# Shorter eigenvector and tridiagonal dependency chains, with unused identity products on TensorE in the eigenvector stage

**Trace summary.** How to read it: one execution, slowest core, us unless ns; L and a number is a source line. 1 busy time by engine, 2 the same in 40 slices (tenths; PEclk the granted TensorE clock), 3 DMA queues, 4 the chain that set the end, 5 groups by cost and what they waited for, 6 DMA issues and landing times.

```text
span 1510.0 us, 22169 instructions
## 1 busy us (share of the span) xinstructions
PE 1105.1 (73%) x5407; PEld 673.1 (45%) x5407; DVE 1023.0 (68%) x4055; ACT 743.4 (49%) x2047; POOL 306.4 (20%) x1038
## 2 busy tenths in 40 slices
PE   3777777777542340158788568999999999479997
PEld 2444555555421130145453356444454444346665
DVE  7777887777779999855676744444434353757876
ACT  2444444444342436024466457775545554367775
POOL 4045555555346551000000000000011030000000
PEclk9999999999999995569998689999999999589999
DMA  5000000000110000000000000000000000000001
GB/s 143 1 1 1 1 1 1 1 2 1 22 31 1 1 0 1 1 0 0 0 0 0 0 0 0 0 0 0 1 0 0 0 1 0 0 8 21 28 21 36
DMA packets 16657, 12.33 MB, mean 8 GB/s; under 512 B 665, under 2 KB 14530, under 8 KB 16578
## 3 DMA queue, kind: packets, MB, share of 16 engines
q1 hardware_dynamic: 16578, 11.49, 2.7%
HBM read 7.23 MB, written 4.19 MB: 8 GB/s over the span
## 4 chain that ended last, share of the span: by engine, by line
PE 53%; DVE 32%; issue 6%; ACT 6%; DMA 1%; DVEq 1%; ACTq 0%; POOL 0%; POOLq 0%
PE P L1370 31%; PE P L704 10%; DVE scal L337 2%; ACT arena L656 2%; DVE arena L467 2%; PE P L1512 2%; DVE arena L521 2%; DVE arena L523 2%; DVE bst_all L922 1%; DVE arena L472 1%; DVE bcol L366 1%; ACT hb L1177 1%; DVE arena L465 1%; PE P L1505 1%; DVE arena L343 1%
## 5 line engine op out<-in xcount | busy, mean ns | idle before, releaser
L1370 PE MATMUL P<-arena,WT 128*128 (+2 forms) x792 | 329.0, 579 | 3.9 <-ACT L1263 2.9
L1370 PEld LDWEIGHTS P<-arena,WT 128*128 128x128 f32 x792 | 151.9, 192 | 181.0 <-issue 167.1
L704 PE MATMUL P<-arena 1*128 1x127 f32 (+62 forms) x504 | 163.0, 431 | 80.8 <-ACT arena L656 57.4
L1276 ACT ACTIVATE arena<-P,bl 128x512 f32<-128x512 f32 (+1 forms) x252 | 153.5, 636 | 139.0 <-PE P L1370 131.6
L704 PEld LDWEIGHTS P<-arena 1*128 1x128 f32 x504 | 124.1, 306 | 132.7 <-DVE arena L347 109.3
L911 POOL COPY arena<-arena 128x512 f32<-128x512 f32 x16 | 21.2, 1366 | 647.0 <-DVE arena L1101 555.2
L1090 DVE TENSOR_TENSOR arena<-arena 128x512 f32<-128x512 f32 (+1 forms) x36 | 22.0, 610 | 137.5 <-ACT arena L1276 137.5
L648 ACT ACTIVATE arena<-arena 1x127 f32<-1x127 f32 (+62 forms) x126 | 32.2, 256 | 154.9 <-DVE arena L358 144.6
L1177 ACT ACTIVATE hb<-xN,nmr,rsd 128x128 f32 (+1 forms) x192 | 78.6, 482 | 55.8 <-PE P L1370 46.9
L197 POOL TENSOR_SCALAR lf<-lf 1x1 f32<-1x1 f32 x210 | 86.1, 410 | 21.9
L704 PE MATMUL P<-arena,Ib 128*128 128x46 bf16 (+1 forms) x318 | 35.5, 273 | 64.0 <-ACT arena L678 63.4
(11 more groups left out here) (497 smaller groups left out, 2514.3 us busy)
## 6 DMA issues: line engine op xcount, KB each, us to landing
out_dram<-xN SPq DMA_DIRECT2D x16, 256.0 KB, 2.3
Wn<-in_L_gnn_Wih_dram SPq DMA_DIRECT2D x4, 256.0 KB, 2.9
Wn<-in_L_gnn_Whh_dram SPq DMA_DIRECT2D x4, 256.0 KB, 2.9
Wqkv<-in_L_gnn_W_dram SPq DMA_DIRECT2D x1, 192.0 KB, 3.6
W1n<-in_L_gnn_W_dram SPq DMA_DIRECT2D x1, 128.0 KB, 4.1
W2n<-in_L_gnn_W_dram SPq DMA_DIRECT2D x1, 128.0 KB, 3.9
Wg<-in_L_gnn_Wg_dram SPq DMA_DIRECT2D x2, 64.0 KB, 3.6
adj<-in_adj_dram SPq DMA_DIRECT2D x1, 64.0 KB, 1.8
```

Of the source, the lines that this page charges most:

```text
L704: def mm(o,l,r,start=True,stop=True): return t.matmul(o,lhsT=l,rhs=r,start=start,stop=stop)
L1276: act(s.gt[u][gate][:,0:cols],P[4*u+gate][:,0:cols],f,bias=s.bl[:,4*(p-1)+gate:4*(p-1)+gate+1]).then_inc(ev('lstm_gates'),1)
L1370: def mm(o,l,r,start=True,stop=True,**k): return t.matmul(o,lhsT=l,rhs=r,start=start,stop=stop,**k)
```

**Starting point.**

| | before |
|---|---|
| time, median of 3 (lowest to highest) | 1511.3 us (1510.47 to 1511.42) |
| the profiled execution: time, span | 1511.8 us, 1510.0 us |
| busy share PE, PEld, DVE, ACT, POOL | 73%, 45%, 68%, 49%, 20% |
| granted TensorE clock, tenths, in 40 slices of 37.75 us | 9999999999999995569998689999999999589999 |
| chain that ended last, by engine | PE 53%, DVE 32%, issue 6%, ACT 6% |

**Task.**

```python
def _L0_gnn_ref(features, A, W1, b1, W2, b2):
    deg = jnp.sum(A, axis=0) + jnp.sum(A, axis=1) - jnp.diagonal(A)
    d_inv_sqrt = jnp.where(deg > 0, jax.lax.rsqrt(deg), 0.0)
    L = jnp.diag(deg) - A
    L_norm = d_inv_sqrt[:, None] * L * d_inv_sqrt[None, :]
    _, U = jnp.linalg.eigh(L_norm)
    agg = jnp.einsum('mn,bnd->bmd', U.T, features)
    h = jax.nn.relu(agg @ W1 + b1)
    out = h @ W2 + b2
    return jnp.einsum('nm,bmd->bnd', U, out)
...
h = jnp.maximum(_layernorm(x, axis=-1), 0.0)
x = x + _L0_gnn_ref(h, adj, L0_gnn_W1, L0_gnn_b1, L0_gnn_W2, L0_gnn_b2)
```

**Modification.** In a Householder step the floor of the squared norm goes into the root as a bias, so one scalar operation of VectorE (L334) goes; the add to the first element waits for the signed root and no longer for the reciprocal; VectorE scales two elements of `v_row` itself, and ScalarE the others, from the reciprocal on; the column is moved by a transpose and the row by a product of only the columns that are still live; one slot of the small iteration moves behind `Bv_row`. In the eigenvector stage squares go to ScalarE and products with the off-diagonal and with the gaps to GpSimd; the chain of seven sign updates becomes one weighted pick; both rounds use the eigenvalues already found in place of Rayleigh quotients, and gap factors that are worked out once. `keep_clock(n)` multiplies the identity by itself in bf16, n times 512 columns, into a bank that nobody reads. Several semaphores are merged under one name.

```diff
         def sign_of_x0(k):
             x0=reflector(k)[:,k+1:k+2]
             c.mark(ts(scal[:,0:1],x0,0.0,2.0,ALU.is_ge,ALU.mult))
-            c.mark(stt(scal[:,3:4],x0,-1.0,x0,ALU.mult,ALU.min))
-        sign_of_x0(0)
+            return c.mark(stt(scal[:,3:4],x0,-1.0,x0,ALU.mult,ALU.min))
+        signed=[sign_of_x0(0)]
         def hh_step(k):
             u,x_next=reflector(k),reflector(k+1)
             x0=u[:,k+1:k+2]
-            v.wait_ge(ev('column_norm2'),k+1)
-            floor=c.mark(ts(scal[:,4:5],scal[:,7:8],-1.0,-1e-30,ALU.mult,ALU.min))
-            c.wait(floor)
+            c.wait(signed[k])
             v.wait_ge(ev('column_norm'),k+1)
-            h=c.mark(ts(scal[:,2:3],scal[:,9:10],scal[:,3:4],scal[:,4:5],ALU.mult,ALU.add))
+            h=c.mark(stt(scal[:,2:3],scal[:,3:4],scal[:,9:10],scal[:,9:10],ALU.subtract,ALU.mult))
             sr=c.mark(ts(scal[:,1:2],scal[:,0:1],-1.0,scal[:,9:10],ALU.add,ALU.mult))
             c.wait(h)
-            ih=c.mark(v.reciprocal(scal[:,10:11],scal[:,2:3]))
-            c.wait(ih)
+            v.reciprocal(scal[:,10:11],scal[:,2:3]).then_inc(ev('v_scale'),1)
+            c.wait(sr)
             v.wait_ge(ev('column_psum'),k+1)
             tt(x0,x0,scal[:,1:2],ALU.add).then_inc(ev('v_unscaled'),1)
-            if k>=LEAF_FROM: leaf_at(2*(k-LEAF_FROM))
             v.wait_ge(ev('row_b'),k+1)
             v.wait_ge(ev('row_xB'),k+1)
             stt(Bv_row[:,k:N],b_row[:,k:N],scal[:,1:2],P[1][0:1,k:N],ALU.mult,ALU.add).then_inc(ev('Bv'),1)
+            v.wait_ge(ev('v_scale'),k+1)
             v.wait_ge(ev('v_unscaled'),k+1)
+            ts(v_row[:,k:k+2],u[:,k:k+2],scal[:,10:11],None,ALU.mult).then_inc(ev('v_scaled'),1)
+            if k>=LEAF_FROM: leaf_at(2*(k-LEAF_FROM))
             v.wait_ge(ev('Bv'),k+1)
             vp=c.mark(ttr(unused_row[:,k+1:N],u[:,k+1:N],Bv_row[:,k+1:N],scal[:,5:6]))
-            v.wait_ge(ev('v_scaled'),k+1)
+            v.wait_ge(ev('v_scaled'),2*k+2)
             x1=c.mark(stt(x1_row[:,k+2:N],Bv_row[:,k+2:N],v_row[:,k+1:k+2],b_row[:,k+2:N],ALU.mult,ALU.add))
             c.wait(vp)
...
             if k>=LEAF_FROM: leaf_at(2*(k-LEAF_FROM)+1)
             v.wait_ge(ev('B_updated'),k+1)
             v.wait_ge(ev('outer_products'),k+1)
...
         c.wait(b)
+        v.sem_inc(ev('twisted'),1)
         c(tt(G[:,:],G[:,:],D_down[:,:],ALU.subtract))
         c(tt(G[:,:],D_up[:,:],G[:,:],ALU.subtract))
-        c(tt(Y_work[:,:],D_down[:,:],D_down[:,:],ALU.mult))
-        c(tt(Y[:,:],D_up[:,:],D_up[:,:],ALU.mult))
+        c(tt(A_X[:,:],G[:,:],G[:,:],ALU.mult))
+        v.wait_ge(ev('squared'),2)
         c(tt(Y_work[:,:],Y_work[:,:],Y[:,:],ALU.add))
-        c(tt(Y[:,:],G[:,:],G[:,:],ALU.mult))
-        c(stt(Y_work[:,:],Y_work[:,:],(8*EPS)**2,Y[:,:],ALU.mult,ALU.add))
+        c(stt(Y_work[:,:],Y_work[:,:],(8*EPS)**2,A_X[:,:],ALU.mult,ALU.add))
         c(v.tensor_reduce(col[:,5:6],Y_work[:,:],AX.X,ALU.min))
         c(ts(choice[:,:],Y_work[:,:],col[:,5:6],None,ALU.is_le))
-        c(ttr(Y_work[:,:],choice[:,:],G[:,:],col[:,6:7]))
-        c(ts(Y_work[:,:],choice[:,:],1.0,None,ALU.subtract))
-        c(tt(inv_up[:,1:N],inv_up[:,1:N],off[:,1:N],ALU.mult))
-        c(tt(inv_up[:,1:N],inv_up[:,1:N],Y_work[:,1:N],ALU.mult))
-        c(v.memset(inv_up[:,0:1],0.0))
-        c(tt(inv_down[:,0:N-1],inv_down[:,0:N-1],off[:,1:N],ALU.mult))
-        c(tt(inv_down[:,0:N-1],inv_down[:,0:N-1],Y_work[:,0:N-1],ALU.mult))
-        c(v.memset(inv_down[:,N-1:N],0.0))
-        c(v.tensor_tensor_scan(Y[:,:],inv_up[:,:],choice[:,:],0.0,ALU.mult,ALU.add))
+        c.mark(ttr(Y_work[:,:],choice[:,:],G[:,:],col[:,6:7]))
+        v.wait_ge(ev('eigen_from_gpsimd'),1)
+        up=c.mark(stt(inv_up[:,1:N],choice[:,1:N],-1.0,inv_up[:,1:N],ALU.add,ALU.mult))
+        down=c.mark(stt(inv_down[:,0:N-1],choice[:,0:N-1],-1.0,inv_down[:,0:N-1],ALU.add,ALU.mult))
+        c.wait(up)
+        c.mark(v.tensor_tensor_scan(Y[:,:],inv_up[:,:],choice[:,:],0.0,ALU.mult,ALU.add))
+        c.wait(down)
...
-        stt_=ttr(Y_work[:,:],Y[:,:],Y[:,:],pair_state[:,2:3])
-        c(stt_)
-        stt_=v.tensor_copy(pair_state[:,4:5],pair_state[:,2:3])
-        stt_.then_inc(ev('norm2'),1)
+        ttr(Y_work[:,:],Y[:,:],Y[:,:],pair_state[:,2:3]).then_inc(ev('norm2'),1)
+        v.wait_ge(ev('norm2'),2)
...
-        c(v.reciprocal(pair_state[:,6:7],pair_state[:,1:2]))
-        c(ts(Y[:,:],Y[:,:],pair_state[:,6:7],None,ALU.mult))
...
+        norm=c.mark(v.reciprocal(pair_state[:,6:7],pair_state[:,1:2]))
+        ts(wide[:,0:N],I[:,:],pair_state[:,0:1],None,ALU.mult).then_inc(ev('eigenvalue_diagonal'),1)
+        c.wait(norm)
+        ts(Y[:,:],Y[:,:],pair_state[:,6:7],None,ALU.mult).then_inc(ev('Y_unit'),1)
+        eb,yb,ya=off[:,16::16],Y[:,16::16],Y[:,15:127:16]
+        c(ts(off_sign[:,:],eb,0.0,2.0,ALU.is_ge,ALU.mult))
+        v.wait_ge(ev('Y_unit'),1)
+        c(ts(block_mass[:,8:9],Y[:,0:1],0.0,2.0,ALU.is_ge,ALU.mult))
+        c(stt(bound_u[:,0:7],off_sign[:,:],-1.0,yb,ALU.add,ALU.mult))
         v.wait_ge(ev('leaf_sign_everywhere'),1)
-        c(ts(sign[:,0:1],block_mass[:,0:1],P[4][:,0:1],None,ALU.mult))
...
+        c(ts(bound_u[:,7:8],block_mass[:,8:9],-1.0,P[4][:,0:1],ALU.add,ALU.mult))
+        c(tt(bound_u[:,0:7],bound_u[:,0:7],ya,ALU.add))
+        c(tt(bound_weight[:,0:7],bound_u[:,0:7],eb,ALU.mult))
+        c.mark(v.memset(gate[:,3:4],1.0))
+        c(stt(bound_weight[:,0:7],bound_weight[:,0:7],-1.0,bound_weight[:,0:7],ALU.mult,ALU.max))
+        c(ts(bound_u[:,0:7],bound_u[:,0:7],0.0,-2.0,ALU.is_ge,ALU.mult))
+        c(ts(bound_u[:,0:7],bound_u[:,0:7],1.0,None,ALU.add))
+        v.wait_ge(ev('squared'),3)
         c(v.tensor_reduce(block_mass[:,0:8],Y_work[:,:].rearrange("p (a b) -> p a b",b=16),AX.X,ALU.add))
...
-        c(ts(gate[:,:],gate[:,:],0.5,None,ALU.is_gt))
-        c(ts(wide[:,0:N],I[:,:],pair_state[:,0:1],None,ALU.mult))
-        c(tt(wide[:,N:2*N],ones[:,:],wide[:,0:N],ALU.mult))
-        v.sem_inc(ev('eigenvalue_diagonal'),1)
+        c(stt(gate[:,:],gate[:,:],0.5,bound_order[:,:],ALU.is_gt,ALU.mult))
         v.wait_ge(ev('eigenvalue_row'),1)
         c(v.tensor_reduce(col[:,0:1],P[5][:,0:N],AX.X,ALU.max))
         c(ts(col[:,0:1],col[:,0:1],1.0,8*EPS,ALU.add,ALU.mult))
-        eb,yb,ya=off[:,16::16],Y[:,16::16],Y[:,15:127:16]
...
-        for b in (0,2,4,6,1,5,3):
-            c(ts(sign[:,1:2],bound_u[:,b:b+1],sign[:,0:1],None,ALU.subtract))
-            c(stt(sign[:,0:1],sign[:,1:2],bound_weight[:,b:b+1],sign[:,0:1],ALU.mult,ALU.add))
+        c(stt(bound_weight[:,0:7],bound_weight[:,0:7],col[:,0:1],gate[:,:],ALU.is_gt,ALU.mult))
+        c(v.tensor_reduce(col[:,1:2],bound_weight[:,:],AX.X,ALU.max))
+        c(ts(bound_weight[:,:],bound_weight[:,:],col[:,1:2],None,ALU.is_equal))
+        c(ttr(bound_weight[:,:],bound_weight[:,:],bound_u[:,:],sign[:,0:1]))
         ts(Y[:,:],Y[:,:],sign[:,0:1],None,ALU.mult).then_inc(ev('Y_ready'),1)
+        ts(gap[:,:],P[5][:,0:N],pair_state[:,0:1],None,ALU.subtract).then_inc(ev('gaps'),1)
+        net.input_variance(v)
         v.wait_ge(ev('Y_T_psum'),1)
         v.tensor_copy(Yt[:,:],P[0][:,0:N]).then_inc(ev('Y_T'),1)
-        net.input_variance(v)
+        net.bias_columns(v,c)
         v.wait_ge(ev('X_psum'),1)
         v.tensor_copy(X[:,:],P[2][:,0:N]).then_inc(ev('X_ready'),1)
-        net.bias_columns(v,c)
+        v.wait_ge(ev('X_ready'),1)
         for q in range(2):
             Xn,XTn=(X,XT) if q==0 else (U,UT)
-            v.wait_ge(ev('A_times_X'),q+1)
-            v.tensor_copy(A_X[:,:],P[3][:,0:N]).then_inc(ev('W_ready'),1)
+            c(tt(tmp[:,:],Xn[:,:],P[5][:,0:N],ALU.mult))
             if q==0:
+                v.wait_ge(ev('X_psum'),2)
                 c.mark(v.tensor_copy(XT[:,:],P[0][:,0:N]))
-                net.input_scale(v,c)
-            v.wait_ge(ev('S_and_G'),q+1)
-            Sx=P[1][:,0:N]
-            Gx=P[2][:,0:N]
-            c(ttr(tmp[:,:],Sx,I[:,:],col[:,0:1]))
-            c(ttr(tmp[:,:],Gx,I[:,:],col[:,1:2]))
-            c(v.reciprocal(col[:,2:3],col[:,1:2]))
-            c(ts(col[:,3:4],col[:,0:1],col[:,2:3],None,ALU.mult))
-            c(ts(wide[:,0:N],I[:,:],col[:,3:4],None,ALU.mult))
-            v.sem_inc(ev('eigenvalue_diagonal'),1)
-            c(tt(tmp[:,:],I[:,:],Gx,ALU.subtract))
-            v.wait_ge(ev('eigenvalue_row'),q+2)
-            c(ts(Y_work[:,:],P[3][:,0:N],col[:,3:4],None,ALU.subtract))
...
-            v.sem_inc(ev('correction'),1)
+            v.wait_ge(ev('A_times_X'),2*q+1)
+            tt(A_X[:,:],P[3][:,0:N],tmp[:,:],ALU.subtract).then_inc(ev('W_ready'),1)
+            if q==0:
+                v.wait_ge(ev('eigen_from_gpsimd'),2)
+                c(v.reciprocal(inverse_gap[:,:],gap[:,:]))
+                c.mark(tt(inverse_gap[:,:],inverse_gap[:,:],far[:,:],ALU.mult))
+            v.wait_ge(ev('A_times_X'),2*q+2)
+            c(tt(G[:,:],P[2][:,0:N],half_near[:,:],ALU.mult))
```

(166 more changed lines are left out.)

43 lines of the change are left out of this document (6 added, 37 removed).

**After the run.** New time over old: 0.9728, so faster.

The changed kernel takes 1470.24 us (median; 1468.32 to 1470.84) against 1511.16 us for the kernel before in the same runs: a ratio of 0.9728, with a 95% interval of 0.9711 to 0.9745. The profiled execution has a span of 1468.4 us, 41.6 us less than the 1510.0 us of before.

What follows compares the result with a forecast made beforehand. Two serial stages were taken to bound the kernel: 126 Householder steps and the chain from the recurrence to `U`. Savings of 12.6, 19.5 and 3 us (clock) sum to 35 us off 1511.3: 1476 us, between 1459 and 1490.

Steps and rivals of the forecast that it cites:

- Householder steps: In each of 126 steps, VectorE's scalars and TensorE's row product meet at `Bv_row`; shortening both saves 0.10 us, 12.6 us in all.
- the 0.11 us: In a Householder step, the row product ended 0.11 us before `Bv_row`; removing L334 alone buys at most that.
- Eigenvector stage: Chain from recurrence to `U`: dropped whole-matrix operations cost about 0.33 us each with their wait; 19.5 us saved together.
- the two rounds: L592 to L633, 25.7 us: Rayleigh quotients, a broadcast product and gap work leave each round, saving 13 us.
- The sign part: L556 to L592, 10.4 us: 14 dependent sign updates and some ten others become about twenty short ones, saving 4.5 us.
- the rival: Eigenvector stage, from the moved-work experiment: moving work to other engines was the main gain, over 8 us, above 1478; no chance given.
- The clock: Where the first layer starts, the clock averages 0.62; the added products should raise it earlier, saving an estimated 3 us.
- The way to a slower kernel: Added scaling and moved slot hold `w_row` back 0.2 us a step, 25 us; ends near 1520 us; slower 0.03.
- Its other half: In the eigenvector chain, added products queue ahead of needed ones and eat most of the 19.5 us saved.

**Why the prediction was right, and where it was not.**

The forecast was 1476 us, between 1459 and 1490; the kernel took 1470.24 us. The main cause of the gain is that two serial stages lost steps that the next one waited for: the 126 Householder steps, 17.3 us in the trace, and the eigenvector stage, 21.8 us. The products of the identity, which the change also adds, had no measurable part: without them the kernel took 1470.53 us.

**Householder steps: right mechanism, wrong size.** The prediction said that VectorE's scalars and TensorE's row product meet at `Bv_row` nearly together, and that both getting shorter would save 0.10 us a step, 12.6 us in all. The steps saved 17.3 us, 0.137 us each. That two paths bound was shown: with VectorE's scalar chain put back alone the kernel took 1482.86 us, with TensorE's two forms put back alone 1480.57 us, with both 1482.42 us, so 12.6, 10.3 and 12.2 us over the changed kernel. A gain that either undoing takes away, and that undoing both hardly makes larger, needs both. What was mis-sized is the average: it was read from one step with 88 live columns. There the prediction also took the 0.11 us between the end of TensorE's row product and `Bv_row` as room for the dropped scalar operation; the changed kernel has the same 0.11 us where TensorE ends last, so it is the hand-over, and the row product itself had to end sooner. The saving is 0.05 us a step in the first 15 steps and 0.21 us in the last 35. In late steps the transpose of 128 columns had still taken 0.37 us for a row of 6, while a product of the live columns takes 0.20 us. In the first steps the product is the longer form: with the old forms of TensorE a step took 3.29 us there, in the changed kernel 3.39 us. About 4 us of the 17.3 remain when both paths are put back. They lie with the rest of the step's change: two elements scaled on VectorE, ScalarE's scaling started from the reciprocal, one slot of the small iteration moved. Part of them lies behind `Bv_row`: in the first 15 steps `w_row` starts 0.85 us after it with both paths put back, 0.94 us before. These were not tried one by one.

**Eigenvector stage: right, a little small.** The prediction counted dropped operations at 0.33 us each: 2 us to the norm, 4.5 us for the signs, 13 us in the two rounds. Measured between the same operations: 1.95, 6.1 and 13.8 us. The sign part was undercounted: the new stretch was expected at 5.9 us and took 4.3. Its some twenty operations, most on seven columns, start only about 0.2 us apart, and TensorE holds none of them up, while the chain of before went through two products there, which the prediction did not name:

```profile
624.20 0.60 PE P L704 x2
...
626.92 0.81 PE P L704 x2
```

For the rounds the cause was shown: with both rounds as before the kernel took 1483.98 us, 13.7 us more. For norm and signs, 8 us together, it rests on the two traces. That the stage gained by spreading work over engines was the rival: with the moved work back on VectorE the kernel took 1471.21 us, about 1 us more and not separated from the changed kernel.

**The clock: the term that failed.** The prediction gave 3 us to the added products, because the clock averaged 0.62 where the first layer starts. They did raise the granted clock, from 0.50 (1.2 GHz) to means of 0.67, 0.72, 1.00 and 0.79 over the stage; TensorE had been nearly idle for some 40 us before (0.6 us busy from 560 to 598 us). The Trainium skill, "TensorE: Matmul & The Clock Gate", Part 1, says that "the default state is throttled, and activity releases the throttle"; this trace agrees in direction. But the stage is only 0.6 us shorter with them, and with the same stage code it varies by 1.0 us between traces (22.8 to 23.8 us). VectorE bounds most of it: without the added products, needed products make up 5.7 us of its chain. The added ones delay the transpose of `Y` by their queue, and the clock is down again for the last correction. The first layer does gain: its first 18 products take 3.63 us with them and 5.32 us without. But by the second layer's residual add that lead no longer stands out: the add starts 182.2 us after the layers' first product without them, and 180.4 to 182.3 us after it in the changed kernel and its five variants that keep them. The step that failed is from a low clock in a stretch to time lost: the eigenvector chain had few matrix products to speed up, and what the first layer gained is lost in the scatter by the second.

**A right total by another route.** The layers did take 2.8 us less, close to the 3 us forecast, but not from the identity products: without them the layers took 847.8 us, still 2.1 us less than before. Nearly all of the difference lies between the start of the LSTM layer's residual add and the first maximum of the attention. Before:

```profile
1289.80:1317.60 27.80, 15.94 (x60) 10.33 (x58) 22.90 (x75) 8.83 (x14) 0.00 (x0) 0.50 0.00 0
1317.60:1336.90 19.30, 9.31 (x56) 5.81 (x56) 6.43 (x21) 8.05 (x17) 0.00 (x0) 0.57 0.00 1
```

The changed kernel:

```profile
1250.80:1276.70 25.90, 16.40 (x60) 10.45 (x58) 22.62 (x76) 8.83 (x14) 0.00 (x0) 0.50 0.00 0
1276.70:1295.20 18.50, 8.44 (x56) 4.97 (x56) 6.35 (x20) 8.05 (x17) 0.00 (x0) 0.60 0.00 1
```

(windows: length, then busy time of PE, PEld, DVE, ACT and POOL, the clock, DMA share and GB/s). 1.9 of these 2.7 us arise at the same granted clock of 0.50, so the clock does not explain them. The change only merges semaphores there; what made that stretch shorter was not tried and stays open. The like loop of the second layer, whose semaphores were merged in the same way, went the other way: from its first to its last residual add it took 25.9 us before and 27.2 us in the changed kernel, and 25.9 us again with the two rounds or the moved work put back, which leave this loop as it is. So the merging alone does not set the pace of these loops.

**The way to a slower kernel** that the prediction named, added work behind `Bv_row` holding back `w_row`, did not come: `w_row` starts 0.64 us after `Bv_row` in the last 35 steps, against 0.63 before, and in the first 15 steps it starts sooner, after 0.85 us against 0.94. Its other half, needed products queued behind the added ones, did come, but as 0.3 us.

**What to carry to other kernels.**

Where two engines' paths meet nearly together, undo each side alone before you credit one: here either side, left long, cost 10 to 13 of the 17 us gained. Take the price of a step that shrinks as it runs from its first and last steps as well as from the middle. Before paying for a higher clock, count the matrix products on the chain of that stretch: a low clock beside a busy VectorE cost little here.
